# Attention and mixture-of-experts kernel: PSUM banks reassigned between scores and transposed probabilities, and the place indices of a shared half tile copied one step later

### What is the reference?

```python
# attention: 16 heads of width 16, causal
q, k, v = heads(ln(x) @ wq.T + bq), heads(ln(x) @ wk.T + bk), heads(ln(x) @ wv.T + bv)
scores = where(causal, -inf, (q @ k.T) / sqrt(16))
x = x + (softmax(scores) @ v) @ wo.T + bo
# experts: 64 experts, the 8 best of each token
t = ln(x)
probs = softmax(t @ gate_w.T)
w, idx = top_k(probs, 8)            # c[e] = w where e was chosen, else 0
for e in range(64):
    h = silu(t @ w13[e][:128].T) * (t @ w13[e][128:].T)
    out += c[e][:, None] * (h @ w2[e].T)
x = x + out
```

### What was edited?

The first tile's scores take two banks in turn (1 and 3), and their matmuls wait for the exponentials of the unit before the last instead of the last. Both heads' transposed probabilities go through bank 2: head 0's transposes wait for ScalarE's copy of head 1 of the unit before, and head 1's transposes wait for VectorE's copy of head 0 and are issued at the end of the unit's step, behind the further work of that step. In the expert stage the places of all three row tiles are copied into `tok` at once; the shared half is copied from there into `tok_two` one expert later, just ahead of the outputs that go with it, and the wait for the earlier send of that buffer moves along.

```diff
--- before.py
+++ after.py
@@ -64,7 +64,7 @@
 
         bank = [ctx.enter_context(nc.psum_tensor(f"bank{i}", [P, 512], fp32)) for i in range(8)]
 
-        ps_s1, ps_s0, ps_t, ps_o, ps_x0, ps_x1 = (bank[0], bank[5]), bank[1], bank[2:4], bank[4], bank[6], bank[7]
+        ps_s1, ps_s0, ps_t, ps_o, ps_x0, ps_x1 = (bank[0], bank[5]), (bank[1], bank[3]), bank[2], bank[4], bank[6], bank[7]
 
         ps_tx, ps_g, ps_u, ps_oa, ps_ob = (bank[0], bank[1]), bank[2], bank[3], (bank[4], bank[6]), (bank[5], bank[7])
 
@@ -125,7 +125,7 @@
         ovi = sb("ovi", [P, 4], i32)
 
         xT = sb("xT", [P, DC, P])
-        tok = [sb(f"tok{i}", [P, 2], i32) for i in range(4)]
+        tok = [sb(f"tok{i}", [P, CAPT], i32) for i in range(4)]
         tok_two = [sb(f"tok_two{i}", [P, 1], i32) for i in range(2)]
         wgt = [sb(f"wgt{i}", [P, CAPT]) for i in range(4)]
 
@@ -565,23 +565,26 @@
                 for h in range(2):
                     pe.matmul(late[:, h * SEQ:(h + 1) * SEQ], qs[:, h, s, P:SEQ], ks[:, s, :],
                               start=(h == 0), stop=False)
-                wait(pe, p0_ready, u)
+                early = ps_s0[s % 2]
+                wait(pe, p0_ready, u - 1)
                 for h in range(2):
-                    pe.matmul(ps_s0[:, h * P:(h + 1) * P], qs[:, h, s, 0:P], ks[:, s, 0:P],
+                    pe.matmul(early[:, h * P:(h + 1) * P], qs[:, h, s, 0:P], ks[:, s, 0:P],
                               start=(h == 0), stop=False)
                 pe.matmul(late[:, :].rearrange("p (h k) -> p h k", h=2)[:, :, P:SEQ], ident_b[:, :], causal2_b[:, :, :],
                           start=False, stop=True).then_inc(s1_done, 1)
-                pe.matmul(ps_s0[:, 0:2 * P].rearrange("p (h k) -> p h k", h=2), ident_b[:, :], causal2_b[:, :, :],
+                pe.matmul(early[:, 0:2 * P].rearrange("p (h k) -> p h k", h=2), ident_b[:, :], causal2_b[:, :, :],
                           start=False, stop=True).then_inc(s0_done, 1)
 
-            def prob_transposes(s, u):
-                for h in range(2):
-                    wait(pe, p1_ready, u + 1)
-                    wait(pe, pt_ready[h], u)
-                    for kt in range(QT):
-                        pe.transpose(ps_t[h][:, (1 + kt) * P:(2 + kt) * P], pr1[s % 2][:, h, kt * P:(kt + 1) * P], ident)
-                    wait(pe, p0_ready, u + 1)
-                    pe.transpose(ps_t[h][:, 0:P], pr0[s % 2][:, h, :], ident).then_inc(t_done[h], 1)
+            def prob_transposes(h, s, u):
+                wait(pe, p1_ready, u + 1)
+                if h == 0:
+                    wait(pe, pt_ready[1], u)
+                else:
+                    wait(pe, pt_ready[0], u + 1)
+                for kt in range(QT):
+                    pe.transpose(ps_t[:, (1 + kt) * P:(2 + kt) * P], pr1[s % 2][:, h, kt * P:(kt + 1) * P], ident)
+                wait(pe, p0_ready, u + 1)
+                pe.transpose(ps_t[:, 0:P], pr0[s % 2][:, h, :], ident).then_inc(t_done[h], 1)
 
             def values(b, par, m):
 
@@ -623,8 +626,9 @@
                     u = unit(b, s)
                     if now:
                         score_pair(b, s, u)
-                    if (now and (n, s) != (0, 0)) or (n == NB and s == 0):
-                        prob_transposes(s - 1, u - 1)
+                    turned = (now and (n, s) != (0, 0)) or (n == NB and s == 0)
+                    if turned:
+                        prob_transposes(0, s - 1, u - 1)
                     if s == 5 and now:
                         values(b, par, 0)
                     elif s == 1 and post:
@@ -687,6 +691,8 @@
                         else:
                             wait(pe, v_ready, b + 1)
                         token_major(ps_x1, xnT, wvp, v_ps)
+                    if turned:
+                        prob_transposes(1, s - 1, u - 1)
 
             batches(pe, step)
 
@@ -830,11 +836,11 @@
                             wait(act, rden_ready, b - 1)
                         exponentials(pr1, ps_s1[s % 2], SEQ, 0, 1, p1_ready)
                         wait(act, nm0_ready, u + 1)
-                        exponentials(pr0, ps_s0, P, 2, 0, p0_ready)
+                        exponentials(pr0, ps_s0[s % 2], P, 2, 0, p0_ready)
                     if (now and (n, s) != (0, 0)) or (n == NB and s == 0):
                         wait(act, t_done[1], u)
                         wait(act, av_done, quartets(b - 1, s + 3))
-                        act.copy(pt[1][(s - 1) % PAIRS][:, :], ps_t[1][:, 0:3 * P]).then_inc(pt_ready[1], 1)
+                        act.copy(pt[1][(s - 1) % PAIRS][:, :], ps_t[:, 0:3 * P]).then_inc(pt_ready[1], 1)
                     if s == 0 and post:
 
                         wait(act, rden_ready, b)
@@ -1031,12 +1037,12 @@
                         dve.reduce_max(nm[:, s % 2, 0:2], ps_s1[s % 2][:, :].rearrange("p (h k) -> p h k", h=2),
                                        axis=AX.X, negate=True).then_inc(nm1_ready, 1)
                         wait(dve, s0_done, u + 1)
-                        dve.reduce_max(nm[:, s % 2, 2:4], ps_s0[:, 0:2 * P].rearrange("p (h k) -> p h k", h=2),
+                        dve.reduce_max(nm[:, s % 2, 2:4], ps_s0[s % 2][:, 0:2 * P].rearrange("p (h k) -> p h k", h=2),
                                        axis=AX.X, negate=True).then_inc(nm0_ready, 1)
                     if (now and (n, s) != (0, 0)) or (n == NB and s == 0):
                         wait(dve, t_done[0], u)
                         wait(dve, av_done, quartets(b - 1, s + 3))
-                        dve.tensor_copy(pt[0][(s - 1) % PAIRS][:, :], ps_t[0][:, 0:3 * P]).then_inc(pt_ready[0], 1)
+                        dve.tensor_copy(pt[0][(s - 1) % PAIRS][:, :], ps_t[:, 0:3 * P]).then_inc(pt_ready[0], 1)
                     if s == 1 and pre:
                         rest_of(xnT, ps_x0, xnTh_ready, xnT_ready, b + 2)
                     if s == 0 and post:
@@ -1196,16 +1202,16 @@
                                       ALU.subtract).then_inc(hl_ready, 1)
                     if n >= 4:
                         dve.wait_ge(sent[k], earlier_sends(q))
-                        if k % 2 == 0:
-                            dve.wait_ge(sent_two[k // 2], q * 16)
-                    places, rest_places = xt[k][:, 0:2, :].bitcast(i16), xt[k][half(k), 2, :].bitcast(i16)
-                    dve.tensor_copy(tok[k][:, :], places[:, :, bass.ds(e + IXC, 1)].rearrange("p j o -> p (j o)"))
-                    dve.tensor_copy(tok_two[k // 2][half(k), :], rest_places[:, bass.ds(e + IXC, 1)])
+                    dve.tensor_copy(tok[k][:, :],
+                                    xt[k][:, :, :].bitcast(i16)[:, :, bass.ds(e + IXC, 1)].rearrange("p j o -> p (j o)"))
                     dve.tensor_copy(wgt[k][:, :], xt[k][:, :, bass.ds(e + PRC, 1)].rearrange("p j o -> p (j o)"))\
                         .then_inc(tw_ready, 1)
                 if n > 0:
                     kk = (k - 1) % 4
                     dve.wait_ge(tw_ready, e)
+                    if n > 4 and kk % 2 == 0:
+                        dve.wait_ge(sent_two[kk // 2], before(q, k)[0] * 16)
+                    dve.tensor_copy(tok_two[kk // 2][half(kk), :], tok[kk][half(kk), 2:3])
                     dve.wait_ge(ob_ps, e)
                     dve.tensor_scalar(osb_two[kk // 2][half(kk), :], ps_ob[kk % 2][half(kk), 0:D],
                                       wgt[kk][half(kk), 2:3], None, ALU.mult).then_inc(ob_out, 1)
```

### Where does the old version spend its time?

How to read it: one execution, slowest core, us unless ns; L and a number is a source line. 1 busy time by engine, 2 the same in 40 slices (tenths; PEclk the granted TensorE clock), 3 DMA queues, 4 the chain that set the end, 5 groups by cost and what they waited for, 6 DMA issues and landing times.

```text
span 630.2 us, 13457 instructions
## 1 busy us (share of the span) xinstructions
PE 453.1 (72%) x3577; PEld 415.2 (66%) x3577; DVE 467.1 (74%) x1334; ACT 379.1 (60%) x1159; POOL 332.4 (53%) x305
## 2 busy tenths in 40 slices
PE   2486989798888888650688998999999999960000
PEld 1475878587776767530688998899898888950000
DVE  5346687887888786757568888888898888942877
ACT  2256778777777878620566776777777777730000
POOL 4230000017777736477776787877877788770000
PEclk9869889998989998985698999999999999985555
DMA  8898989898767555353898988898898889846995
GB/s 275 320 350 333 367 305 364 311 339 266 272 215 268 208 196 201 97 222 143 268 318 253 296 283 258 287 288 290 287 303 274 279 275 286 259 129 243 396 349 216
DMA packets 67394, 171.56 MB, mean 272 GB/s; under 512 B 12405, under 2 KB 30229, under 8 KB 65312
## 3 DMA queue, kind: packets, MB, share of 16 engines
q1 hardware_dynamic: 51440, 131.28, 62.5%
q0 software_dynamic: 15920, 39.88, 16.6%
HBM read 91.75 MB, written 83.68 MB: 278 GB/s over the span
## 4 chain that ended last, share of the span: by engine, by line
issue 19%; POOL 15%; DMA 13%; DVE 9%; PE 5%; ACT 3%; POOLq 1%; DVEq 1%; SPq 0%; ACTq 0%
POOL pairs L466 9%; DMA pairs<-osb_two,tok_two 6%; POOL routed L458 4%; DMA rows<-pairs 4%; DMA xall<-pairs 2%; ACT pr L821 2%; POOL pairs L473 2%; PE bank L553 1%; DVE xlo L1172 1%; PE bank L703 1%; DVE nm L1031 1%; DVE osb_two L1210 1%; DVE rows L1235 1%; ACT osb L904 1%; DVE hT L1191 0%
## 5 line engine op out<-in xcount | busy, mean ns | idle before, releaser
L458 POOL DMA_INDIRECT routed<-rows,slots x128 | 125.5, 980 | 158.0 <-DMA routed<-pad_rows 101.3
L466 POOL DMA_INDIRECT pairs<-osb,tok x128 | 152.4, 1191 | 48.0 <-issue 41.2
L821 ACT ACTIVATE pr<-bank,nm 128x256 f32<-128x256 f32 (+1 forms) x256 | 104.1, 418 | 59.1 <-DVE nm L1031 58.2
L703 PE MATMUL bank<-xhi,whi 128*128 128x320 f32 x256 | 85.3, 333 | 0.0
L713 PE MATMUL bank<-cst,xt 128*128 128x128 f32 x384 | 54.6, 279 | 38.2 <-DMA xt<-routed 19.6
L703 PE MATMUL bank<-xhi,wlo 128*128 128x320 f32 x256 | 80.0, 313 | 0.0
L703 PE MATMUL bank<-xlo,whi 128*128 128x320 f32 x256 | 80.0, 312 | 0.0
L1031 DVE TENSOR_REDUCE nm<-bank 128x2 f32<-128x512 f32 x64 | 44.1, 689 | 47.1 <-PE bank L572 46.3
L713 PEld LDWEIGHTS bank<-cst,xt 128*128 128x128 f32 x384 | 43.2, 143 | 43.3 <-DVE xlo L1172 20.3
L1172 DVE TENSOR_TENSOR xlo<-bank,xhi 128x320 fp32r<-128x320 f32 x128 | 56.4, 479 | 10.3 <-ACT xhi L875 9.3
L898 ACT CAST hhi<-hT 128x320 fp32r<-128x320 f32 x64 | 29.5, 460 | 57.2 <-DVE hT L1191 56.9
(11 more groups left out here) (172 smaller groups left out, 1285.7 us busy)
## 6 DMA issues: line engine op xcount, KB each, us to landing
routed<-pad_rows SPq DMA_DIRECT2D x32, 880.0 KB, 7.9
wexp<-experts_dram SPq DMA_DIRECT2D x65, 384.0 KB, 3.2
xt<-routed SPq DMA_DIRECT2D x64, 352.0 KB
q_stack<-parts SPq DMA_DIRECT2D x64, 128.0 KB
k_stack<-parts SPq DMA_DIRECT2D x32, 256.0 KB
xall<-pairs SPq DMA_DIRECT2D x8, 1024.0 KB, 6.7
rows<-pairs SPq DMA_DIRECT2D x8, 1024.0 KB, 7.5
xt<-routed SPq DMA_DIRECT2D x64, 88.0 KB
```

Of the source, the lines that this page charges most:

```text
L458: pool.indirect_dma_start(out=routed, out_offset=bass.IndirectOffsetOnAxis(ap=slots[:, t, k:k + 1], axis=0), in_=rows[:, t, :], in_offset= ...
L466: pool.indirect_dma_start(out=pairs, out_offset=bass.IndirectOffsetOnAxis(ap=tok[k][:, j:j + 1], axis=0), in_=osb[k][:, j, :], in_offset=N ...
L703: last = pe.matmul(dst, a, b, start=(c == i == j == 0), stop=(c == chunks - 1 and i == 1))
L821: last = act.activation(dst[s % 2][:, h, :], src[:, h * n:(h + 1) * n], ACT.Exp, bias=nm[:, s % 2, maxima + h:maxima + h + 1], scale=1.0, ...
```

### What were the times without the change?

| | us |
|---|---|
| median of 3 runs | 629.2 |
| lowest, highest | 626.85, 629.46 |
| the profiled execution | 632.01 |
| its span | 630.2 |
| PE busy (TensorE) | 453.1 (72%) |
| DVE busy (VectorE) | 467.1 (74%) |
| ACT busy (ScalarE) | 379.1 (60%) |
| POOL busy (GpSimd) | 332.4 (53%) |

### Did it help?

Faster: a run takes 3.1% less time than it did.

The changed kernel takes 612.53 us (median of 5 runs, 609.57 to 612.75), the kernel before 629.46 us (median of 5, 626.85 to 631.52). The ratio is 0.9693, with a 95% interval of 0.9652 to 0.9734: 17 us less.

A forecast was written before the change was run, and what follows sets the result against it. Attention units, before about 285 us, were taken as bound by a loop of exponentials, next scores and maxima, and GpSimd as nearly full in the expert stage. 629 - 2 (attention) - 6 (experts) = 621 us, range 606 to 634.

The forecast's parts named there:

- GpSimd, which sends, was taken to be nearly full: Expert stage: GpSimd waits only 5.6 us for outputs and its 35.2 us issue gaps stay, so about 6 us gained, not 15.
- the second score bank gives 10 to 12 us: Attention stage: second bank removes TensorE's 32.0 us wait for exponentials, but transposes wait instead; 10 to 12 us less in all.
- the held back rdenT: Attention stage: ScalarE copies head 1 before rdenT, delaying VectorE's aT; 1.3 us for each of seven batches, 9 us lost.
- 2 us less in attention: Attention stage, net: 10 to 12 us from the second score bank, less 9 us for rdenT copied later; 2 us less.
- 6 us less in the experts: Expert stage: VectorE's 25.8 us wait for the shared half's send vanishes, but GpSimd is nearly full; about 6 us less.

### Why the prediction had the direction right and the size wrong

The prediction was 621 us (606 to 634), 8 us less than before; the kernel takes 612.5 us, 17 us less, inside that range but twice the gain that was forecast.

**The main cause: one wait of VectorE in the expert stage, moved one expert later.** Before the change VectorE waited, in every even expert, for the earlier indirect send of the half tile that two experts share to land, ahead of the copies of places and weights that ScalarE's scaling of the outputs needs. It stood there 29.6 us over the stage, and TensorE stood 18.2 us waiting for VectorE behind it. The changed kernel waits for it just ahead of the shared half's own outputs, about one expert (3.5 us) later, where the send has nearly always landed. The stage from first send to last went from 245.1 us to 222.0 us. With the expert half of the change alone the kernel took 605.0 us for 630.9 us before, and with the early wait put back into the changed kernel 631.0 us, with 27.5 us of idle time ahead of those copies again. The form of the copies (33.2 us in all before, 30.7 us after) is not the cause. The groups with the two waits, of VectorE's copy of the places and of TensorE's transposes, in the kernel before:

```profile
L1202 DVE CAST tok<-xt 128x2 int32 (+1 forms) x64 | 11.2, 175 | 29.6 <-DMA pairs<-osb_two,tok_two 29.5
L713 PE MATMUL bank<-cst,xt 128*128 128x128 f32 x384 | 54.6, 279 | 38.2 <-DMA xt<-routed 19.6 <-DVE xlo L1172 18.2
```

and in the changed one:

```profile
L1205 DVE CAST tok<-xt 128x3 int32 (+1 forms) x64 | 10.4, 163 | 0.8 <-DMA pairs<-osb,tok 0.8
L1214 DVE COPY tok_two<-tok 64x1 int32<-64x1 int32 x64 | 9.3, 145 | 4.2 <-DMA pairs<-osb_two,tok_two 3.1
L719 PE MATMUL bank<-cst,xt 128*128 128x128 f32 x384 | 54.5, 280 | 16.6 <-DMA xt<-routed 15.7 <-DVE xlo L1178 0.8
```

**The step that failed: GpSimd, which sends, was taken to be nearly full, so that the experts would give about 6 us and not 15.** The prediction saw this wait, its 25.8 us in 210 us and TensorE's 15.2 us behind it, and then cut the gain to 6 us, because GpSimd waited only 5.6 us for outputs and its issue gaps of 35.2 us would stay. The gaps did stay (36.3 us). But that GpSimd hardly waits was read from its spans, and they are no measure of its capacity. The groups of its sends in the kernel before (busy us, mean ns, idle before):

```profile
L466 POOL DMA_INDIRECT pairs<-osb,tok x128 | 152.4, 1191 | 48.0 <-issue 41.2 <-ACT osb L904 5.6 <-DVE osb_two L1210 1.2
L473 POOL DMA_INDIRECT pairs<-osb_two,tok_two x32 | 36.2, 1130 | 9.8 <-issue 9.8
```

and in the changed one:

```profile
L466 POOL DMA_INDIRECT pairs<-osb,tok x128 | 128.7, 1005 | 39.0 <-issue 38.1 <-DVE osb_two L1216 0.6 <-ACT osb L910 0.3
L473 POOL DMA_INDIRECT pairs<-osb_two,tok_two x32 | 45.8, 1432 | 9.7 <-issue 9.7
```

Spans and issue gaps add up to 239.6 us of the 246 us from the first send's start to the last one's end before the change, 97%, and to 222.3 us of 223 us after it: GpSimd looks full both times, with the same 160 sends. The durations of one send (min, median and max in ns), before:

```profile
L466 POOL DMA_INDIRECT pairs<-osb,tok x128: 983/986/2071, 320.8 to 564.6; - x128
L473 POOL DMA_INDIRECT pairs<-osb_two,tok_two x32: 983/987/1629, 326.2 to 565.9; - x32
```

and after:

```profile
L466 POOL DMA_INDIRECT pairs<-osb,tok x128: 983/986/1590, 323.3 to 544.0; - x128
L473 POOL DMA_INDIRECT pairs<-osb_two,tok_two x32: 983/1493/2337, 329.0 to 545.3; - x32
```

The shortest pace in these rows is a span of 0.98 us and a gap of 0.30 us, 1.28 us a send. For the 160 sends of the stage that is 205 us, an estimate, of the 245 us before: 84%, and not 97%. What the spans hold beyond 0.985 us each is 31 us before and 17 us after. It is not work of the sends: the spans of the shared half's sends grew from 1130 to 1432 ns in the mean while those of the others shrank from 1191 to 1005 ns. The last section shows what these longer spans go with: they end shortly after ScalarE's outputs, so that GpSimd seems to have waited for outputs for up to 31 us more than the 5.6 us that stand in the list of waits. On such instructions the Trainium skill, "Perfetto Trace Analysis", section "DMA Instruction — SWDGE (GPSIMD)", says that the profile's end is when the last descriptor is written and that there is no marker for the start. In the traces here the length of such a span is indeed not the length of the work: it lies between 0.98 and 2.34 us for sends of one kind.

The size could have been taken from TensorE. Its 15.2 us in 210 us would be 18 us over the 245 us of the stage (15.2 x 245 / 210), an estimate, and 23.1 us were gained there. Once the wait was gone, TensorE was busy 99.7% of the stretch of 180 us, and its matmuls set the pace, 222.0 / 64 = 3.47 us an expert, above the 3.2 us (2.5 x 1.28) that GpSimd needs by the same estimate. So three quarters of what the stage gave could be read before the change from TensorE's wait.

**Also wrong: that the second score bank gives 10 to 12 us.** The prediction had cut TensorE's 32.0 us of waiting to 10 to 12 us, because head 1's transposes would now wait for VectorE's copy of head 0; it cut too little. The second bank for the first tile's scores does take away the wait, 34.8 us for the exponentials over the whole stage, but 27.8 us of waiting appear before the transposes, 20.7 us of them for VectorE's copy of head 0 out of the shared bank. With the rdenT copy put ahead of ScalarE's copy of head 1, the two parts cancel: a batch took 29.51 us, 29.53 us in the kernel before. With the second score bank then taken back a batch took 30.46 us, so the second score bank is worth 0.7 to 0.95 us a batch, depending on which batches it is compared with, and sharing the transposes' bank costs about as much.

**Right in kind: the held back rdenT.** The prediction said 1.3 us for a batch. ScalarE now waits for head 1's transposes, which stand at the end of TensorE's step, ahead of its copy of rdenT, and VectorE's aT and all maxima behind it come later. With rdenT copied first the kernel took 600.8 us for 612.5 us, a batch took 1.18 us less, and VectorE's idle time before aT fell from 21.8 us to 8.2 us. But the batches with the held back copy also had a lower granted clock (0.89 for 0.96); between batches with the same clock of 0.94 the copy made 0.3 us, and that the rest is its doing too is not shown.

**The sum as measured.** Predicted was 2 us less in attention and 6 us less in the experts. By the two traces, whose executions lie 22.4 us apart and not 17, the expert stage gave 23.1 us, and the first send came 2.4 us later than before. By the times, the expert half alone gave 26 us (605.0 for 630.9 us), and the attention half alone cost 1.6 us by the medians (632.5 for 630.9 us) and 3 us by the ratio of 1.0048. The two misses have opposite signs, so that the total lies nearer to the forecast than its larger term does, which is luck. The whole change, at 612.5 for 629.5 us, gave 6 to 7 us less than the sum of its halves; the intervals of the two ratios of faster kernels (0.9505 to 0.967, and 0.9652 to 0.9734) are wide enough to hold most of that, and how much the attention half costs beside the other, 2 us or up to 8, stays open.

### What carries over to other kernels?

Before a wait for a transfer is judged harmless because the engine that issues it looks full, take that engine's capacity from the shortest of its instructions, with the gap between them, times their number, not from the sum of its spans and gaps: here that was 84% for a seeming 97%. A wait that guards a buffer belongs at the instruction that writes that buffer, behind whatever other engines need; of this the Trainium skill, "DMA: Bandwidth & Descriptors", section "Rules for kernel authors", says to issue early and to wait on the semaphore late, and the runs agree: here one such wait, moved by one expert, was worth all of the 17 us. A PSUM bank won by making two users share another one is paid for in their hand-overs, and work moved to the end of a step delays everything that another engine has queued behind its copy: here the bank was worth 0.7 to 0.95 us a batch, the sharing cost about as much, and a copy queued behind the moved work went with 0.3 to 1.2 us more.

### What did the runs show of the hardware that was not expected?

A span of GpSimd's indirect sends can be twice as long as the work needs, with the usual gap of 0.30 us ahead of it and no wait named in the profile. From the steady part of the expert stage of the kernel before, with ScalarE's scaling of the next outputs (timeline, start and duration in us):

```profile
423.21 2.02 POOL L466 DMA_INDIRECT pairs<-osb,tok  x1 [0.30 <-issue]
...
423.50 0.84 ACT L904 ACTIVATE osb<-bank,wgt 128x256 f32<-128x256 f32 x2
...
425.54 0.99 POOL L466 DMA_INDIRECT pairs<-osb,tok  x1 [0.30 <-issue]
...
426.81 0.83 ACT L904 ACTIVATE osb<-bank,wgt 128x256 f32<-128x256 f32 x2
426.83 1.31 POOL L466 DMA_INDIRECT pairs<-osb,tok  x1 [0.31 <-issue]
```

The scaling of an expert's outputs, which GpSimd has to wait for before it sends them, ends at 424.34 us, and the long span at 425.23 us, 0.89 us behind it; then 427.64 and 428.14 us, 0.50 us. It is so throughout: 49 of the 160 sends before the change took more than 1.05 us, and 32 after it, and in each of them ScalarE's scaling of an expert's outputs ended inside the span, 0.49 to 0.91 us before the span's end. So the longer spans seem to hold GpSimd's wait for the next outputs. That is argued from the times in the traces; no run was made for it.
